# Input and output projection of a period as 64-row halves, on either side of the scores for the maxima

### Which function is being tuned?

```python
def attention(x):                      # NQ=16 heads, NKV=4, HD=64
    q, k, v = lora_proj(x, Wq), lora_proj(x, Wk), lora_proj(x, Wv)
    q, k = rope(q, cos, sin), rope(k, cos, sin)
    k, v = repeat(k, 4), repeat(v, 4)
    attn = softmax(q @ k.T / sqrt(64))
    return lora_proj(attn @ v, Wo)     # 1024 -> 128

x = x + layernorm(attention(layernorm(x)))
x = x + layernorm(experts(layernorm(x)))   # 64 routed, top 8, and 2 shared
```

### Which lines change?

In batches 1 to 14, in the periods that have both an input projection job and a pair of the output projection (6, 8, 9, 10, 12 and 13), each of the six matmuls is split into two of 64 rows. A matmul of the input projection in `ps_prep` alternates with one of the output projection in `ps_post`, in opposite halves of the rows. The first six go ahead of the scores for the maxima, the other six behind them. VectorE takes the rope products of such a period behind the two maxima instead of ahead of them.

```diff
--- before.py
+++ after.py
@@ -266,6 +266,7 @@
     o_high = sem("o_high")
     o_low = sem("o_low")
     projected = sem("projected")
+    half_projected = sem("half_projected")
     y_copied = sem("y_copied")
     post_stat = sem("post_stat")
     post_rstd = sem("post_rstd")
@@ -367,6 +368,11 @@
     O_PROJ = 6
     Y_COPY, Y_NORMED = 14, 15
 
+    BOTH = [r for r in PROJ_AT if O_PROJ <= r < O_PROJ + PAIRS]
+
+    def joint(b, r):
+        return 0 < b < NB - 1 and r in BOTH
+
     def spread_at(r, side):
 
         pair = 2 * (r - SPREAD) + (side == 4)
@@ -1080,11 +1086,13 @@
                 if b > 0 and spread_at(r, 1) is not None:
                     scale_out(b - 1, spread_at(r, 1))
                 kind, c, n = job_at(t, 1)
-                if kind == "proj":
+                if kind == "proj" and not joint(b, r):
                     rope_products(c, n)
                 if t + AHEAD < ALL:
                     maxima(2 * (t + AHEAD))
                     maxima(2 * (t + AHEAD) + 1)
+                if joint(b, r):
+                    rope_products(c, n)
                 kind, c, n = job_at(t, 2)
                 if kind == "turn":
                     stack_lo(c, n)
@@ -1316,6 +1324,39 @@
             mm(ps_post[:], wo_lo[:, pair, :], o_hi[:, n % 2, :], start=False, stop=False)
             mm(ps_post[:], wo_hi[:, pair, :], o_lo[:, n % 2, :], start=False, stop=(pair == PAIRS - 1)).then_inc(projected, 1)
 
+        def project_halves(t, second):
+
+            kind, c, n = job_at(t, 1)
+            a, r = t // PERIODS - 1, t % PERIODS
+            pair = r - O_PROJ
+            at = a * PAIRS + pair
+            (tt, col), bank = tile_and_columns(n), prep_bank(c, (kind, n))
+            tokens, cols = slice(tt * P, tt * P + P), slice(col * 512, col * 512 + 512)
+            rows_in, rows_out = slice(0, HD), slice(HD, P)
+            if second:
+                rows_in, rows_out = rows_out, rows_in
+                pe.wait_ge(half_projected, 2 * (a * len(BOTH) + BOTH.index(r) + 1))
+            else:
+                wait_prep_free(t, 1)
+                if pair == 0:
+                    pe.wait_ge(scaled, at + PAIRS)
+                else:
+                    pe.wait_ge(projected, at)
+                pe.wait_ge(o_low, at + 1)
+            inward = [(xt_hi, wqkv_hi), (xt_hi, wqkv_lo), (xt_lo, wqkv_hi)]
+            outward = [(wo_hi, o_hi), (wo_lo, o_hi), (wo_hi, o_lo)]
+            for term, ((xt, w), (wo, o)) in enumerate(zip(inward, outward)):
+                begin, end = not second and term == 0, second and term == 2
+                last_in = mm(bank, xt[rows_in, tokens], w[rows_in, cols], start=begin, stop=end)
+                last_out = mm(ps_post[:], wo[rows_out, pair, :], o[rows_out, at % 2, :], start=begin and pair == 0,
+                              stop=end and pair == PAIRS - 1)
+            if second:
+                last_in.then_inc(prep_pe, 1)
+                last_out.then_inc(projected, 1)
+            else:
+                last_in.then_inc(half_projected, 1)
+                last_out.then_inc(half_projected, 1)
+
         def turn_y(a):
             pe.wait_ge(y_copied, a + 1)
             for t in range(TT):
@@ -1414,12 +1455,17 @@
                     spread_inverse(b - 1, spread_at(r, 1))
                 if b == NB - 1:
                     ahead(r, 1)
-                prepare(t, 1)
-                if b > 0 and O_PROJ <= r < O_PROJ + PAIRS:
-                    project(b - 1, r - O_PROJ)
+                if joint(b, r):
+                    project_halves(t, False)
+                else:
+                    prepare(t, 1)
+                    if b > 0 and O_PROJ <= r < O_PROJ + PAIRS:
+                        project(b - 1, r - O_PROJ)
                 if t + AHEAD < ALL:
                     scores(2 * (t + AHEAD))
                     scores(2 * (t + AHEAD) + 1)
+                if joint(b, r):
+                    project_halves(t, True)
                 prepare(t, 2)
                 if t > 0:
                     attend(t - 1)
```

### What did one profiled run look like?

The page is one execution under the profiler, slowest core; times in us unless marked ns, Lnnn a source line. Parts: engine busy times, 40 slices in busy tenths (PEclk is TensorE's granted clock), DMA queues, the critical chain, the costliest instruction groups (busy, mean ns, idle before and its releaser), DMA issues.

```text
span 2604.2 us, 36130 instructions
## 1 busy us (share of the span) xinstructions
PE 2389.0 (92%) x13182; PEld 1402.4 (54%) x13182; DVE 1671.0 (64%) x2851; ACT 1279.5 (49%) x1803; POOL 1835.3 (70%) x1350
## 2 busy tenths in 40 slices
PE   7899999999999999999999999999878888888988
PEld 4444454545445454544545454454456666666666
DVE  4656656575666657566665756666757767676764
ACT  1344444444444444444444444444446767676766
POOL 2476777878677777867777787776666666666767
PEclk7899999999999999999999999999999999999999
DMA  1000000000000000000000000002000000000000
GB/s 55 5 9 1 13 1 13 1 13 1 13 13 1 13 1 13 1 13 13 1 13 1 13 1 13 9 1 61 9 21 21 13 25 13 25 13 25 17 17 21
DMA packets 59419, 34.20 MB, mean 13 GB/s; under 512 B 4022, under 2 KB 58340, under 8 KB 58988
## 3 DMA queue, kind: packets, MB, share of 16 engines
q1 hardware_dynamic: 57452, 30.55, 4.1%
q10 hardware_dynamic: 1792, 1.36, 0.2%
HBM read 23.51 MB, written 8.39 MB: 12 GB/s over the span
## 4 chain that ended last, share of the span: by engine, by line
PE 49%; POOL 20%; DVE 14%; issue 13%; ACT 4%; POOLq 0%; DVEq 0%; DMA 0%; SPq 0%; ACTq 0%
POOL gated_lo L577 13%; PE ps_out L1278 11%; DVE neg_max L886 7%; PE ps_pair L1260 5%; PE ps_pair L1237 4%; ACT probs L652 4%; PE ps_pair L1266 3%; PE ps_pair L1262 3%; PE ps_pair L1264 3%; POOL probs_sum L560 3%; PE ps_prep L1221 3%; PE ps_prep L1214 2%; PE ps_sum L1290 2%; POOL o_lo L570 2%; PE ps_post L1315 2%
## 5 line engine op out<-in xcount | busy, mean ns | idle before, releaser
L886 DVE TENSOR_REDUCE neg_max<-ps_pair 128x2 f32<-128x1024 f32 x512 | 601.4, 1218 | 176.4 <-PE ps_pair L1237 176.4
L652 ACT ACTIVATE probs<-ps_pair 128x1024 f32<-128x1024 f32 x512 | 502.1, 1026 | 215.7 <-PE ps_pair L1266 213.6
L577 POOL TENSOR_TENSOR gated_lo<-gated,gated_hi 128x512 fp32r<-128x512 f32 x320 | 422.0, 1333 | 206.6 <-ACT gated_hi L705 168.6
L1278 PE MATMUL ps_out<-probs,v_sb 128*64 128x512 f32 x2048 | 497.7, 607 | 0.0
L560 POOL TENSOR_TENSOR probs_sum<-probs_sum,probs 128x1024 f32<-128x1024 f32 x128 | 304.4, 2378 | 215.9 <-ACT probs L652 215.9
L556 POOL TENSOR_TENSOR probs_sum<-probs 128x1024 f32<-128x1024 f32 x128 | 303.9, 2374 | 201.0 <-ACT probs L652 199.0
L563 POOL TENSOR_TENSOR probs_sum<-probs_sum,probs 128x1024 f32<-128x1024 f32 x128 | 302.6, 2364 | 18.9 <-POOL probs_sum L560 0.9
L856 DVE TENSOR_TENSOR rope_c<-ps_prep,cos_sb 128x256 f32<-128x256 f32 (+1 forms) x180 | 108.4, 602 | 255.8 <-PE ps_prep L1216 255.5
L1278 PEld LDWEIGHTS ps_out<-probs,v_sb 128*64 128x64 f32 x2048 | 124.7, 136 | 224.7 <-issue 224.7
L662 ACT ACTIVATE o_t<-ps_out 128x512 f32<-128x512 f32 x128 | 76.4, 597 | 343.9 <-PE ps_out L1278 343.9
L1260 PE MATMUL ps_pair<-q_block,k_pair 64*128 64x512 f32 x1024 | 231.4, 447 | 8.3 <-DVE neg_max L886 8.3
(11 more groups left out here) (201 smaller groups left out, 4496.4 us busy)
## 6 DMA issues: line engine op xcount, KB each, us to landing
x_in<-in_L_attn_x_dram SPq DMA_DIRECT2D x16, 256.0 KB, 3.2
x_again<-in_L_attn_x_dram SPq DMA_DIRECT2D x16, 256.0 KB, 3.5
x_after_attention<-y_t SPq DMA_DIRECT2D x16, 256.0 KB, 2.4
x_in<-x_after_attention SPq DMA_DIRECT2D x16, 256.0 KB, 2.9
xe_again<-x_after_attention SPq DMA_DIRECT2D x16, 256.0 KB, 3.3
out_dram<-out_sb SPq DMA_DIRECT2D x16, 256.0 KB, 2.3
sel_raw<-const_sel_dram SPq DMA_DIRECT2D x1, 1024.0 KB, 7.5
spread_raw<-const_spread_dram SPq DMA_DIRECT2D x1, 1024.0 KB, 7.5
```

What stands on the lines that cost most here:

```text
L577: nc.gpsimd.tensor_tensor(gated_lo[:, c % RING, :], gated[:, c % RING, :], gated_hi[:, c % RING, :].bitcast(F32), ALU.subtract).then_inc(g ...
L652: nc.scalar.activation(probs[:, s % 4, :, :], ps_pair[s % 2][:], ACT.Exp).then_inc(exp_done, 1)
L886: nc.vector.reduce_max(neg_max[:, group % 2, qt, pair % GP:P:HD], ps_pair[i][:], AX_X, negate=True).then_inc(max_done, 1)
L1278: last = mm(ps_out[HD * j:HD * j + HD, :], v_sb[b % 2][:, kt, kv * HD:(kv + 1) * HD], probs[:, s % 4, j, :], start=(kt == 0), stop=(kt == ...
```

### What were the times without the change?

| what | value |
|---|---|
| time, median of 3 runs | 2608.02 us (2605.62 to 2608.49) |
| profiled execution, its own time | 2606.02 us |
| profiled execution, its span | 2604.2 us |
| TensorE matmuls busy | 2389.0 us (92%) |
| GpSimd busy | 1835.3 us (70%) |
| VectorE busy | 1671.0 us (64%) |
| ScalarE busy | 1279.5 us (49%) |
| from 1036 to 1100 us, of 64: PE, POOL, DVE, ACT busy | 62.91, 53.62, 36.62, 29.48 us |

### Faster or slower?

Slower: a run takes 2.0% more time than it did.

The changed kernel takes 2660.11 us (median of 4 runs, 2657.93 to 2661.59) against 2607.38 us before (median of 4 runs, 2605.62 to 2608.49): a ratio of 1.0202, 95% interval 1.0185 to 1.022. It is slower by 52.7 us. The profiled execution took 2657.93 us, its span is 2656.1 us.

What follows compares the result with a forecast made beforehand. TensorE was taken to bound the changed periods; bank waits and late low parts less saved switches gave 3.2 us per batch, 45 us over 14, lowered to 37 for overlap: 2645 us, between 2605 and 2672, slower 0.78.

Steps and rivals of the forecast that it cites:

- The bank of the rope products: Projection bank, free at 4.8 us, wanted by TensorE at 3.75: waits of 1.1 us in periods 9, 13; 0.5 in 6, 10.
- The low part late in periods 9 and 13: GpSimd idles for the rope products; low part ready at 7.5 us, joined projection wants it at 6.4: 1.1 us each.
- The switches saved: On TensorE, two 64-row/128-row switches of 0.2 us go: about 0.36 us saved in each of 84 periods, 30 us in all.
- the reading that 64-row and 128-row matmuls cost a change-over: TensorE, period 8 before: first projection matmul 0.43 against 0.23 us, four 64-row matmuls 0.66 against 0.46, read as switching price.
- The strongest way to the other side: Waits absorbed as earlier maxima start next scores sooner and GpSimd catches up; only switches count: 2580 us; faster given 0.16.
- The sum: Per batch 2 x 1.1 + 2 x 0.5 + 2 x 1.1 - 6 x 0.36 = 3.2 us, times 14 = 45 us.
- The cut: The 45 us loss lowered to 37 us because some of it overlaps with waits already there.

### Why the prediction came out right, and what it left out

The forecast was 2645 us, 37 us slower, between 2605 and 2672 us. It became 2660.11 us, 52.7 us slower. The main cause is that TensorE waits in its queue for results of two other engines: 31 us for the rope products, of which there was no wait before, and 27.5 us more for the low part of the attention output. With the rope products put between the two maxima and the low part ahead of GpSimd's rotation (both results brought forward), and TensorE's order left as in the change, the kernel took 2603.38 us: the loss is gone with these two waits. About 6 us of what came back is a wait for the low part that the kernel before has too.

**The bank of the rope products.** The forecast was that products behind both maxima hold the projection bank 1.1 us too long in periods 9 and 13, and 0.5 us in 6 and 10. That mechanism is right. Measured were 0.86 us in 9 and 13, and 0.29 and 0.22 us in 6 and 10. Bringing the products forward alone gave 24 us back (2636.45 us). Moving them back alone, in the kernel before with whole matmuls, made it 2707.02 us. So late products alone cost that kernel 100 us. In the changed kernel only the first half of the projections stands ahead of the scores, so the maxima of period 8 start 1.1 us sooner (1.36 us behind the last transposed score against 2.45 us there), and that held this part down.

**The low part late in periods 9 and 13.** The forecast was 1.1 us each. GpSimd did idle for the products as described, 1.08 us in period 8 and 91 us in all, and TensorE waited 0.59 and 0.50 us for the low part. The chain is right, the size was about half. In the trace of the changed kernel the low part is ready 7.4 us behind the transposed scores of period 8 (1083.43 to 1090.87 us), as forecast (7.5), but TensorE wants it only at 6.8 us (1090.25), not at 6.4. The wait for the exponentials, below, had held it up by 0.46 us in period 8: the second scores and the step behind them take 0.92 us (1084.14 to 1085.06) in place of two steps of 0.23 us. That covers the delay.

**The low part wanted too early in period 6.** This was the term left out. The joined projection needs the low part at its first matmul, where before a whole input projection ran ahead of that need. In period 6 nothing is late yet, since period 5 is unchanged, and still the wait grew from 0.49 to 1.36 us, times 14 batches 12 us. With the rope products between the maxima no wait for them was left, and that kernel still took 2636.45 us, with 33.4 us of waits for the low part, in periods 6 and 10. So even with the products in time a loss is left. With all halves ahead of the scores and the rope products first it was 2661.02 us, 28.6 us of it more waits for the low part and 24 us more for the maxima; but there the two groups of halves also wait for each other, so that figure is no measure of the early need alone. The forecast named the early need only for periods behind late products.

**The switches saved.** The forecast took 0.36 us per changed period, 30 us in all, off TensorE. TensorE in period 8 of the kernel before:

```profile
1054.56 0.40 PE L1266 MATMUL ps_pair<-max_rows,sel_max 64*128 64x512 f32 x2
1054.88 0.50 PE L1214 MATMUL ps_prep<-wqkv_hi,xt_hi 128*128 128x512 f32 x1
1055.22 0.40 PE L1215 MATMUL ps_prep<-wqkv_lo,xt_hi 128*128 128x512 f32 x1
...
1056.15 0.39 PE L1317 MATMUL ps_post<-o_lo,wo_hi 128*128 128x512 f32 x1
1056.46 0.73 PE L1237 MATMUL ps_pair<-k_pair,q_block 64*128 64x512 f32 x4
1057.13 1.94 PE L1278 MATMUL ps_out<-probs,v_sb 128*64 128x512 f32 x8
```

From the last 64-row pair to the first 128-row matmul it is 0.32 us and 0.34 us to the next, where steps without a change take 0.23 us: 0.20 us for that change. Back to 64 rows the first step is 0.31 us, and the three steps from the last 128-row matmul to the first attend matmul take 0.98 us, of which the change to attend stays. So the reading that 64-row and 128-row matmuls cost a change-over holds, and 0.36 us for two of them is about right. The Trainium skill, "TensorEngine Tiling (Array Packing)", section "Key Properties", says that "Changing tiling mode (not just tile) drains the TensorE"; the trace agrees, with these longer steps. What came of it was less. With both results brought forward and the second scores behind the second halves, the four stretches from attend to attend that end in periods 8, 9, 12 and 13 became 0.27 to 0.32 us shorter than before, and in period 8 from the last transposed score to the first attend matmul it is 2.31 us against 2.57 us: 0.26 us, about 22 us in 84 periods. In that kernel the second group of halves gives 0.13 us back, as its first two steps take 0.25 and 0.34 us with one pair of scores ahead of it. In the changed kernel, with two pairs ahead of it, that loss is not seen, but a wait stands in every changed period and hides the saving.

**What the saving ran into.** The strongest way to the other side was said to be that earlier maxima let the next scores start sooner. The opposite took place in periods 8 and 12. The scores for the maxima, 1.0 us earlier (the first 0.94 us behind the last transposed score in period 8, against 1.90 us), want the second pair of banks while ScalarE's exponentials still read it: 0.20 to 0.29 us of wait and a restart behind it. That is more than the switches save, for from the last transposed score to the first attend matmul period 8 takes 2.66 us against 2.57 us before. With both results brought forward the kernel had 14.9 us more of that wait than before. Putting the second scores behind the second halves took it away, and the time fell by 19.3 us to 2584.09 us.

**The sum.** The terms gave 45 us per execution, cut to 37 for overlap with waits already there. The cut was wrong in sign: TensorE's new waits add up to 68 us (31.2 rope products, 27.5 low part, 6.7 exponentials, 2.5 stacked queries). Less the 30 us that the forecast gave the switches, 38 us are left of the 52.7. Most of the other 15 us is what a wait costs beyond its listed length, a term that the forecast put at nothing. A listed wait starts at the end of the matmul before, 0.39 us after its start, where the next one would have started after 0.23 us; and the first step behind it is longer. For the low part in period 9 it is 0.99 us to the first half and 0.31 us to the next (1090.02 to 1091.01 to 1091.32), 0.84 us more than two steps of 0.23, for a wait listed as 0.59. For the exponentials in period 8 it is 0.46 us for 0.20. So each costs about 0.25 us more, and the 56 new waits of these two kinds would make 14 us, by this estimate.

### What carries over to other kernels?

Splitting work so that a half runs earlier also moves its needs: list every input of the moved group and ask when each is there, not only whether the producer got slower. And when two results of an engine feed an in-order matmul queue, put first in time the one that the queue reaches first; rope products between the two maxima took away 31 us of waits and added 11 us for the second maxima. An order that saves time on the busiest engine pays only once its next consumers are looked at too: the same halves cost 52.7 us where the other engines changed only in that the rope products went behind the maxima, and won 22.7 us (6 us of it on a wait that was there before) when the low part, the rope products and the second scores had been moved with them.

### What did the runs show of the hardware?

Two 64-row matmuls of 512 columns, in opposite halves of the rows and into different banks, start within 0.01 us of each other and take 0.23 us as a pair, the same as one 128-row matmul, also when they accumulate results of unrelated products. The Trainium skill, "TensorEngine Tiling (Array Packing)", section "Key Properties", says that "Different tiles can execute LdWeights and Matmul in parallel"; the trace agrees, as the weight loads of the two halves also start within 0.01 us of each other (1083.20 and 1083.21 us in the changed kernel). Behind the idle gap at 1091.01 us in the changed kernel the two streams come 0.03 us apart, and the first step takes 0.31 us. Changing from 64-row to 128-row matmuls costs 0.20 us over two steps in the kernel before.

A semaphore between two groups of halves into the same two banks costs 0.48 us from start to start when they are back to back, against 0.23 us without one. With two pairs of scores between the groups nothing of that is seen: in period 9 of the changed kernel the second group starts 0.46 us behind the first of the two pairs (1091.78 to 1092.24 us), 0.23 us for each. With one pair between them, the second scores being moved behind the second group, the first two steps of the second group take 0.25 and 0.34 us. No wait is listed there; that it is this semaphore is not shown.
